# Half of a chunk's gate logits as products and sums on VectorE

### What does this kernel compute?

```
xf      = layernorm(x)                                   # N x 128
logits  = xf @ gate_w.T + gate_b                         # N x 8
logits  = logits * rsqrt(mean(logits**2) + eps) * rms_w
g       = max(softmax(logits / 0.5))
norm_g  = g / (g + 1e-6)                                 # counts never mask here
h       = gelu(xf @ w1[e] + b1[e])                       # every expert
y       = h @ w2[e] + b2[e]
x       = x + norm_g * sum over e of y
```

### Which lines change?

For chunks 1 to 15 the logits of the first two tiles leave TensorE. The rows of gate_w are spread to all partitions by one DMA. For each of the two tiles VectorE multiplies the tile's normalized rows with all eight rows of gate_w (128 x 1024 products) and sums each group of 128; these four instructions stand in steps 9, 10, 12 and 13. `gate_in` moves from step 13 to 14, `gate_max` from 14 to 15, and `gate_out` from step 10 to step 3, except in chunk 0. `gate_in` adds the bias to the two halves separately.

```diff
+        gw_rows = Pr[0][:, 0:E * D].rearrange("p (e d) -> p e d", d=D)
+        product = Pr[1][:, 0:E * D].rearrange("p (e d) -> p e d", d=D)
+        ROWS = CT // 2
...
+                sp.dma_start(Pr[0][:, 0:E * D], gate_w.rearrange("e d -> (e d)").unsqueeze(0).to_broadcast([P, E * D])).then_inc(gw_rows_in, 16)
...
                     dve.wait_ge(lg_ready, c + 1)
...
-                    dve.tensor_tensor(lg2[:, :, :], parts[:, :, 0, :], gate_bc[:, 0:1, :].to_broadcast([P, CT, E]),
+                    first = ROWS if after(c, 1) else 0
+                    some = slice(first, CT)
+                    if first:
+                        dve.wait_ge(lg_rows_done, ROWS * c)
+                        dve.tensor_tensor(lg[:, 0:first, :], lg_rows[:, :, :], gate_bc[:, 0:1, :].to_broadcast([P, first, E]), ALU.add)
+                    dve.tensor_tensor(lg2[:, some, :], parts[:, some, 0, :], gate_bc[:, 0:1, :].to_broadcast([P, CT - first, E]),
                                       ALU.add).then_inc(bias_added, 1)
                     dve.wait_ge(bias_added, c + 1)
-                    dve.tensor_tensor(lg[:, :, :], lg2[:, :, :], parts[:, :, 1, :], ALU.add).then_inc(fv, 1)
+                    dve.tensor_tensor(lg[:, some, :], lg2[:, some, :], parts[:, some, 1, :], ALU.add).then_inc(fv, 1)
...
+                def row_products(c, k):
+                    dve.wait_ge(gw_rows_in, 16)
+                    dve.wait_ge(xn2_done, c + 1)
+                    if k or after(c, 2):
+                        dve.wait_ge(lg_rows_done, ROWS * (c - 1) + k)
+                    dve.tensor_tensor(product, xn2[:, k, :].unsqueeze(1).to_broadcast([P, E, D]), gw_rows,
+                                      ALU.mult).then_inc(products, 1)
+
+                def row_logits(c, k):
+                    dve.wait_ge(products, ROWS * (c - 1) + k + 1)
+                    dve.tensor_reduce(lg_rows[:, k, :], product, axis=AX.X, op=ALU.add).then_inc(lg_rows_done, 1)
...
-                        if k == 10:
+                        if k == 10 and not after(c, 1):
                             gate_out(c, u)
+                        if k == 3 and after(c, 1):
+                            gate_out(c, u)
+                        if more and k in (9, 12):
+                            row_products(c + 1, k // 12)
+                        if more and k in (10, 13):
+                            row_logits(c + 1, k // 13)
                         if more and k == 11:
                             low_x(c + 1, 1 - u)
-                        if more and k == 13:
+                        if more and k == 14:
                             gate_in(c + 1)
-                        if more and k == 14:
+                        if more and k == 15:
                             gate_max(c + 1)
                         low_hidden(c, k)
...
                 def logits(c, u):
                     pe.wait_ge(xlo_done, c + 1)
-                    for k in range(CT):
+                    for k in range(ROWS if after(c, 1) else 0, CT):
```

More of the change, by code:

```diff
@@ L202, in preln_block @@
         yT = On[:, 0:2, :].rearrange("p a q -> p (a q)")
+        lg_rows = sb("lg_rows", [P, CT // 2, E], F32)
         lg = sb("lg", [P, CT, E], F32)
@@ L218, in preln_block @@
         sum_banks = [banks[1], banks[0]]
+        gw_rows_in, products, lg_rows_done = sem("gw_rows_in"), sem("products"), sem("lg_rows_done")
         b1_in, gw_in, b2_in = sem("b1_in"), sem("gw_in"), sem("b2_in")
```

### Where does the old version spend its time?

The page is one execution under the profiler, slowest core; times in us unless marked ns, Lnnn a source line. Parts: engine busy times, 40 slices in busy tenths (PEclk is TensorE's granted clock), DMA queues, the critical chain, the costliest instruction groups (busy, mean ns, idle before and its releaser), DMA issues.

```text
span 980.3 us, 26300 instructions
## 1 busy us (share of the span) xinstructions
PE 948.6 (97%) x8870; PEld 788.1 (80%) x8870; DVE 794.8 (81%) x3290; ACT 641.7 (65%) x995; POOL 533.0 (54%) x512
## 2 busy tenths in 40 slices
PE   7799999999999999999999989999999999999997
PEld 6678888888888888888888758888888888888885
DVE  4789999999999999999998856777777777777775
ACT  3255656565565546465555557888888888888886
POOL 2157877878686867768685763333333333333330
PEclk9599999999999999999999999999999999999999
DMA  5455555646465555546454300000000000000000
GB/s 127 111 138 136 150 139 140 158 122 169 120 162 131 131 150 129 145 121 154 110 138 119 100 27 19 12 12 12 11 11 11 11 11 11 11 11 11 11 13 21
DMA packets 80208, 81.43 MB, mean 83 GB/s; under 512 B 12164, under 2 KB 67492, under 8 KB 80100
## 3 DMA queue, kind: packets, MB, share of 16 engines
q1 hardware_dynamic: 71124, 63.23, 24.9%
q10 hardware_dynamic: 8976, 16.81, 7.3%
HBM read 7.64 MB, written 4.19 MB: 12 GB/s over the span
## 4 chain that ended last, share of the span: by engine, by line
PE 74%; DVE 17%; issue 5%; ACT 2%; DMA 1%; SPq 1%; POOL 0%; ACTq 0%; DVEq 0%; POOLq 0%
PE bank L1074 18%; PE scores_q L1067 14%; DVE scores_q L677 9%; PE bank L1003 6%; PE scores_k L1067 5%; PE scores_q L974 4%; PE bank L1014 4%; PE scores_q L977 4%; DVE qmax L677 4%; PE scores_k L987 3%; PE bank L956 3%; PE bank L1022 2%; DVE q_lo L661 2%; PE scores_k L989 2%; PE bank L1032 2%
## 5 line engine op out<-in xcount | busy, mean ns | idle before, releaser
L677 DVE CUSTOM_DVE_ANT_0 scores_q<-scores_q,mask 128x128 f32<-128x128 f32 x1008 | 324.1, 394 | 16.5 <-PE scores_q L974 14.9
L771 DVE TENSOR_TENSOR Qstack<-probs,Qstack 128x512 fp32r<-128x512 f32 x256 | 177.2, 693 | 99.9 <-ACT probs L611 97.7
L542 ACT ACTIVATE probs<-scores_k 128x1536 f32<-128x1536 f32 x126 | 183.0, 1452 | 58.9 <-PE scores_k L989 55.2
L1074 PE MATMUL bank<-Qstack,w_hi 128*128 128x512 f32 x512 | 202.4, 395 | 2.3 <-DVE Qstack L771 2.2
L389 POOL TENSOR_SCALAR_AFFINE_SELECT probs<-probs 128x512 f32<-128x512 f32 x256 | 156.9, 637 | 46.8 <-ACT probs L542 45.3
L609 ACT ACTIVATE Qstack<-scores_q,b_col 128x512 fp32r<-128x512 f32 x192 | 132.2, 688 | 49.2 <-PE scores_q L1067 30.0
L677 DVE DVE_READ_ACCUMULATOR2_ANT qmax<- 128x1 f32 x1024 | 143.8, 140 | 0.7
L532 ACT ACTIVATE O<-bank 128x256 f32<-128x256 f32 x124 | 44.3, 382 | 149.5 <-PE bank L1003 93.4
L611 ACT ACTIVATE probs<-scores_q,b_col 128x512 f32<-128x512 f32 x192 | 130.7, 681 | 0.0
L398 POOL TENSOR_TENSOR probs<-probs 128x512 f32<-128x512 f32 x93 | 117.6, 1278 | 2.6
L1074 PEld LDWEIGHTS bank<-Qstack,w_hi 128*128 128x128 f32 x512 | 96.0, 187 | 27.2 <-issue 2.6
(11 more groups left out here) (165 smaller groups left out, 1936.8 us busy)
## 6 DMA issues: line engine op xcount, KB each, us to landing
Qstack<-q_hi SPq DMA_DIRECT2D x248, 128.0 KB, 3.9
rdb<-rden SPq DMA_DIRECT2D x256, 64.0 KB, 2.0
Qstack<-q_lo ACTq DMA_DIRECT2D x120, 128.0 KB, 4.1
X<-in_L_attn_x_bld SPq DMA_DIRECT2D x16, 256.0 KB, 3.0
out<-probs SPq DMA_DIRECT2D x16, 256.0 KB, 2.3
w_raw<-in_L_ffn_w SPq DMA_DIRECT2D x8, 256.0 KB, 3.1
Qstack<-On SPq DMA_DIRECT2D x8, 128.0 KB, 2.3
probs<-in_L_attn_Wq SPq DMA_DIRECT2D x2, 256.0 KB, 4.3
```

The source lines that it names most:

```text
L542: act.activation(Pr[(NG * u + t) % PR][:, 0:PG], bank[:, :, :].rearrange("p a q -> p (a q)"), ACT.Exp).then_inc(exp_done, 1)
L677: ins = dve.tensor_tensor_reduce(part, part, late, 1.0, MASKED, ALU.add, ALU.max, qmax[:, G * t + j, min(a_, 1):min(a_, 1) + 1])
L771: dve.tensor_tensor(h_lo[k % NH], hid[k % NH], h_hi[k % NH].bitcast(F32), ALU.subtract).then_inc(hlo_done, 1)
L1074: ins = pe.matmul(sum_banks[u][:, :], ws[:, k, :], hs[k % NH], start=(k == 0 and m == 0), stop=(k == HC - 1 and m == 2))
```

### How long did it take before?

| | us |
|---|---|
| median of 3 runs | 981.9 |
| the profiled execution | 982.06 |
| its span | 980.3 |
| busy PE (TensorE matmul) | 948.6 (97%) |
| busy DVE (VectorE) | 794.8 (81%) |
| busy ACT (ScalarE) | 641.7 (65%) |
| busy POOL (GpSimd) | 533.0 (54%) |

### What did the forecast say?

TensorE, without idle time, was taken to bound the chunks. Per chunk +1.2 us (steps 14, 15) + 1.6 (steps 3, 4) - 0.4 (matmuls) = about +2.4, times fifteen +36 us: 1,018 us, range 1,000 to 1,036.

### What happened to the run time?

The kernel now needs 3.6% more time.

The changed kernel takes 1,017.75 us (median of 4 runs, 1,017.18 to 1,019.83) where the kernel before takes 981.91 us (median of 4 runs, 980.73 to 982.26): ratio 1.0361, 95% interval 1.034 to 1.0382, or 36 us more. The profiled execution took 1,019.83 us, its span is 1,018.1 us.

What follows compares the result with a forecast made beforehand.

Steps and rivals of the forecast that it cites:

- steps 3 and 4 would then cost TensorE 1.6 us a chunk: Chunk start: ez ends after VectorE reaches gate_out in step 3, blocking low_hidden(3); step 4 adds statistics; 1.6 us of waiting.
- steps 14 and 15 would cost 1.2 us: Chunk end: low_hidden's slack is used up and gate_in and gate_max follow at once; TensorE waits 1.2 us.
- the slack is gone: From step 9 low_hidden falls behind about 0.4 us a step, using up down(k)'s some 0.6 us by steps 14 and 15.
- 0.4 us a chunk would be saved on TensorE: Four of eight small matmuls leave TensorE; the eight take 0.81 us, so about 0.4 us a chunk, 6 us over fifteen.
- an added instruction takes 1.2 us: Each of VectorE's four added 1,024-element instructions takes an estimated 1.2 us, 4.9 us a chunk.
- the 22.7 of the prediction: VectorE's busy time with the added instructions: about 22.7 of 24.2 us a chunk, before its waits.
- the first power takes 1.01 us: At the chunk's end gate_max has to wait for a power on GpSimd that takes 1.01 us.
- The way to the other side: Products fit VectorE's idle 6.5 us, slack absorbs delays, ez is ready, TensorE keeps 0.4 us: 976 us; faster given 0.05.

### Why was the prediction right in its time and wrong in a step?

The prediction was 1,018 us, in a range of 1,000 to 1,036; the changed kernel took 1,017.75 us.

The main cause of the 36 us is where the gate now stands in VectorE's program. `gate_in`, `gate_max` and `gate_out` are the parts of the gate; `low_hidden(k)` is VectorE's own work of step k, and `down(k)` the matmuls on TensorE that need it. `gate_max`, in step 15, waits 0.90 us for a power on GpSimd, and `gate_out`, in step 3, waits 1.43 us for the 5.81 us power `ez`. VectorE works in order, so the `low_hidden` behind each wait is late, and TensorE, which had no idle time in a chunk before, waits at `down(15)`, `down(3)` and `down(4)`. With these places alone, without any product on VectorE and with all logits on TensorE, the kernel took 1,017.25 us where the kernel before took 983.82 us beside it, and VectorE's two waits were the same 0.90 and 1.43 us.

Why one step later costs so much for `gate_in` and `gate_max` can be read from the kernel before (L734 is the start of `gate_in`, L609 the first gelu, L771 `low_hidden(13)`):

```profile
776.61 0.18 DVE L734 TENSOR_TENSOR lg<-scores_k,gate_bc 128x32 f32<-128x32 f32 x1
...
776.99 0.69 ACT L609 ACTIVATE Qstack<-scores_q,b_col 128x512 fp32r<-128x512 f32 x1 [1.02 <-PE scores_q L1067]
...
778.28 0.69 DVE L771 TENSOR_TENSOR Qstack<-probs,Qstack 128x512 fp32r<-128x512 f32 x1 [0.62 <-ACT probs L611]
```

While the eight logit matmuls hold TensorE for 0.81 us, ScalarE stands idle for 1.02 us, so step 13 is the one with the most room on VectorE: `gate_in` fits in, and 0.62 us are still left over. With the gate's places alone that room stood empty, as a wait of 1.61 us in front of `low_hidden(13)`; `gate_in` then filled step 14, and `low_hidden(14)` began without a wait, close to the power that `gate_max` needs. No run moves `gate_in` and `gate_max` by themselves.

- That VectorE would come to `gate_out` before `ez` ends, and that steps 3 and 4 would then cost TensorE 1.6 us a chunk: right, though VectorE's wait was 1.43 us and not "about a microsecond". The trace shows 0.85 and 0.67 us lost there and 0.08 us for each restart, 1.7 us. With `gate_out` in step 7, all else kept, the kernel took 1,000.07 us: about 18 us of the 36 hang on that one place.
- That steps 14 and 15 would cost 1.2 us: right in size (0.18 and 0.90 us, and the restarts), but the reason given for it is the step that failed. The prediction said that the four added instructions make `low_hidden` fall behind by about 0.4 us a step from step 9 on, so that by steps 14 and 15 "the slack is gone"; it named `gate_max`'s wait for the power beside it, but not as the cause. The delay does not grow: in steps 9 to 14 of the changed kernel `low_hidden` began 0.61, 0.50, 0.30, 0.64, 0.45 and 0.68 us after the gelu that it needs, and only behind `gate_max`'s wait, in step 15, 1.66 us. And the products are not needed for the loss: with the gate's places alone `down(15)` loses 0.70 us. That the term came out at its size is thus in part luck. The products are what makes `down(14)` wait, and part of the wait at `down(15)`, but these waits only take the place of the 0.4 us that the matmuls gave back.
- That 0.4 us a chunk would be saved on TensorE, 6 us in all: no. With all eight matmuls put back into the changed kernel it took 1,019.75 us, 2.0 us more and not 6, and its ratio to before was 1.0356, against 1.0361. TensorE waits for VectorE a little later in any case, so most of the time saved is waited away. In the prediction's sum the 0.4 us was right only because the waits at `down(14)` and `down(15)` contain it again.
- That an added instruction takes 1.2 us: right, 1.22 us for a product and 1.21 us for a sum. VectorE's busy time rose by 4.0 us a chunk to 21.72 and not to the 22.7 of the prediction (its own figures, 17.72 and 4.9, give 22.6), as an instruction can begin before the one ahead of it ends: a `low_hidden` at 770.14, where the sum ahead of it ends at 770.22. But the added instructions do not make the time in these places: they add 1.0 us over the places alone (26.78 against 26.71 us a chunk), and 2.8 us where `gate_out` is in step 7. Nor are they free: with the gate in its old steps the products alone took 1,023.28 us, since `gate_out` and a sum then stand in front of the same `low_hidden`, and `gate_max` waits 0.90 us for its power in its old step 14, too. The change's places are thus no worse than the old ones once the products are there; each half alone costs about the whole.
- That the first power takes 1.01 us: no, it took 1.41 us. In the kernel before, VectorE began `low_hidden` 0.54 us after the power began; now, and with the places alone or the products alone, it begins 0.15 us ahead of it. The Trainium skill, in "SBUF — State Buffer", section "SBUF: two separate sides", says that a VectorE operation with two inputs in SBUF and a GpSimd operation that reads SBUF exclude each other, and the one that starts second waits. The longer power agrees with that in its direction: it took 0.40 us longer, where that `low_hidden` still had 0.54 us to run; no run isolates it.

Of the delays of `low_hidden` named above, the first and the last, steps 9 and 14, in the trace of the changed kernel (L616 is the second gelu, L793 `low_hidden`):

```profile
762.45 0.68 ACT L616 ACTIVATE probs<-scores_q,b_col 128x512 f32<-128x512 f32 x1
...
763.74 0.68 DVE L793 TENSOR_TENSOR Qstack<-probs,Qstack 128x512 fp32r<-128x512 f32 x1
...
770.41 0.68 ACT L616 ACTIVATE probs<-scores_q,b_col 128x512 f32<-128x512 f32 x1
...
771.77 0.69 DVE L793 TENSOR_TENSOR Qstack<-probs,Qstack 128x512 fp32r<-128x512 f32 x1
```

The way to the other side, 976 us, needed `ez` in time at `gate_out` and the delays taken up by the slack. With `ez` in time (step 7) the kernel still took 1,000 us, mainly for the wait in step 15: without the products and with `gate_out` in step 7, some 14 us remain over the kernel before (999.51 us against 984.66 beside it, ratio 1.0138). In a chunk of that run 0.78 us go at `down(15)`, and about 0.3 us where the later `gate_out` holds up the transposes of step 9.

### What carries over to other kernels?

Free time on an engine that works in order is not one pool: ask which waited-for instruction stands behind the one that you add or move, and whether what the moved one waits for is done by then. A short instruction moved to a step where another engine's result isn't ready costs its wait, and here two such moves cost nearly as much (36.7 us in the chunks) as 4.9 us of added work a chunk did (40.8 us). Idle time on that engine can have a cause, here the logit matmuls on TensorE: what fits into it in one step need not fit a step later. Time taken from the bounding engine just ahead of a place where it will wait is not won.

### What did the runs show of the hardware?

A power of 128 x 4 elements on GpSimd takes 1.01 us or 1.41 us, the longer time when a VectorE subtraction with both inputs in SBUF began 0.15 us earlier. The kernel before has both: its power for the gate takes 1.01 us, and another of the same shape, for the layer norm, 1.41 us:

```profile
764.66 0.69 DVE L771 TENSOR_TENSOR Qstack<-probs,Qstack 128x512 fp32r<-128x512 f32 x1
...
764.81 1.41 POOL L410 TENSOR_TENSOR rstd<-var_eps,neg_half 128x4 f32<-128x4 f32 x1 [3.32 <-DVE var_eps L714]
```

The other way round no such delay shows: during the 5.81 us of `ez` the `low_hidden` of VectorE that begin within it keep their 0.69 us, as the one at 778.02 in the changed kernel, begun 3.7 us after `ez`:

```profile
774.31 5.81 POOL L427 TENSOR_TENSOR ez<-euler,z 128x32 f32<-128x32 f32 x1 [0.98 <-DVE z L763]
...
778.02 0.69 DVE L793 TENSOR_TENSOR Qstack<-probs,Qstack 128x512 fp32r<-128x512 f32 x1 [1.01 <-ACT probs L616]
```

The section of the Trainium skill named above has the GpSimd operation, too, hold the pair of ports for its whole length; this row differs, and the measurement decides.

TensorE pays about 0.08 us for each restart after a wait: 0.31 us between the first two matmuls where 0.23 us is usual. The same 0.31 us stands in the kernel before without a wait, behind the small logit matmuls (776.01 to 776.32).
